# Attention and feed-forward block on eight cores: normalised tokens held in SBUF through the first slice, keys transposed pair by pair inside it

**Trace summary.** The page is one execution under the profiler, slowest core; times in us unless marked ns, Lnnn a source line. Parts: engine busy times, 40 slices in busy tenths (PEclk is TensorE's granted clock), DMA queues, the critical chain, the costliest instruction groups (busy, mean ns, idle before and its releaser), DMA issues.

```text
span 2522.8 us, 53911 instructions; the slowest of 8 cores (2506.5 to 2522.8 us)
## 1 busy us (share of the span) xinstructions
PE 2127.2 (84%) x19104; PEld 640.6 (25%) x19104; DVE 1467.7 (58%) x1910; ACT 2126.0 (84%) x2273; POOL 266.5 (11%) x250
## 2 busy tenths in 40 slices
PE   2444677777878999999989999999989999999397
PEld 1222222222222222222222222222222222222133
DVE  4554577777776777433358776332377675332693
ACT  1323899999998999899998998999989998999381
POOL 2322011111110000001000000010100000110200
PEclk8676899999999999999999999999999999999698
DMA  7998655556552222233232332333322222331134
GB/s 226 290 298 269 214 176 174 182 187 189 173 185 104 99 90 108 78 134 124 99 126 101 105 110 93 112 120 113 123 98 102 82 78 84 125 118 60 44 106 145
DMA packets 82353, 343.27 MB, mean 136 GB/s; under 512 B 8368, under 2 KB 28848, under 8 KB 67760
## 3 DMA queue, kind: packets, MB, share of 16 engines
q1 hardware_dynamic: 70064, 297.87, 35.0%
q0 software_dynamic: 12032, 41.95, 4.8%
HBM read 281.07 MB, written 58.72 MB: 135 GB/s over the span
## 4 chain that ended last, share of the span: by engine, by line
ACT 42%; PE 24%; DVE 14%; issue 11%; DMA 7%; ACTq 1%; DVEq 0%; POOL 0%; SPq 0%; POOLq 0%
ACT e L543 40%; PE aux L676 8%; PE sc L618 7%; PE nd L636 6%; DMA resid<-x_tok 5%; PE sm L645 2%; DVE st L305 2%; DVE den L360 2%; DVE tz L464 1%; DVE tc L292 1%; ACT kst L515 1%; ACTq L542 1%; DVE den L357 1%; DMA wl<-w_piece 1%; DVE ta L384 1%
## 5 line engine op out<-in xcount | busy, mean ns | idle before, releaser
L543 ACT ACTIVATE e<-sc 128x1024 bf16<-128x1024 f32 x2048 | 1979.6, 1023 | 119.9 <-PE sc L618 92.0
L618 PE MATMUL sc<-kb 64*128 64x512 bf16 x4096 | 805.5, 389 | 156.7 <-ACT e L543 138.2
L636 PE MATMUL nd<-e,vb 128*32 128x512 bf16 x8192 | 638.9, 389 | 4.8 <-DVE num L344 2.9
L618 PEld LDWEIGHTS sc<-kb 64*128 64x128 bf16 x4096 | 207.0, 92 | 979.9 <-issue 979.9
L645 PE MATMUL sm<-e,ones 128*32 128x512 bf16 x4096 | 403.4, 384 | 0.0
L676 PE MATMUL aux<-xq,w1t 128*128 128x512 bf16 x1024 | 295.2, 392 | 63.1 <-DVE ta L394 26.4
L676 PE MATMUL aux<-hq,w2t 128*128 128x512 bf16 x1024 | 279.5, 383 | 1.6 <-DVE hq L465 1.2
L412 DVE TENSOR_SCALAR ta<-aux,b2q 128x512 f32<-128x512 f32 x24 | 18.0, 749 | 289.8 <-PE aux L676 289.8
L636 PEld LDWEIGHTS nd<-e,vb 128*32 128x32 bf16 x8192 | 124.5, 94 | 241.2 <-issue 241.2
L598 PE MATMUL tp<-ident,vst 128*128 128x128 bf16 x512 | 55.9, 276 | 138.3 <-DVE vst L318 137.9
L344 DVE COPY num<-nd 128x512 f32<-128x512 f32 x32 | 22.1, 691 | 243.7 <-PE sm L645 243.7
(11 more groups left out here) (82 smaller groups left out, 1480.8 us busy)
## 6 DMA issues: line engine op xcount, KB each, us to landing
kb<-Kd SPq DMA_DIRECT2D x32, 2048.0 KB, 9.0
vb<-Vd SPq DMA_DIRECT2D x32, 2048.0 KB, 11.6
resid<-x_tok SPq DMA_DIRECT2D x16, 2048.0 KB, 16.8
wl<-w_piece SPq DMA_DIRECT2D x64, 512.0 KB, 4.2
w1t<-w1q SPq DMA_DIRECT2D x128, 256.0 KB, 2.6
w2t<-w2q SPq DMA_DIRECT2D x32, 1024.0 KB, 5.8
Vd<-vst POOLq DMA_DIRECT2D x16, 1024.0 KB, 15.9
Kd<-kst SPq DMA_DIRECT2D x16, 1024.0 KB, 10.6
```

The lines of the kernel that those rows point to most:

```text
L543: a.activation(t["e"][k % NE], t["sc"][k % 2], AF.Exp, bias=t["shift"], scale=1.0).then_inc(S["exp"], 1)
L618: ins = te.matmul(t["sc"][k % 2][:, h * SW:(h + 1) * SW], kb[rows, kt * 128:(kt + 1) * 128], kb[rows, s * SW:(s + 1) * SW], start=True, st ...
L636: te.matmul(t["nd"][c:c + 32, :], vb[:, kt * 128 + c:kt * 128 + c + 32], e[:, h * SW:(h + 1) * SW], start=(kt == 0), stop=(kt == NKT - 1), ...
```

**Timings so far.**

| what | value |
| --- | --- |
| time, median of 3 executions | 2523.53 us |
| the profiled execution's own time | 2524.34 us |
| its span on the slowest core | 2522.8 us |
| spans of the 8 cores | 2506.5 to 2522.8 us |
| TensorE busy (matmul) | 2127.2 us, 84% |
| ScalarE busy | 2126.0 us, 84% |
| VectorE busy | 1467.7 us, 58% |
| GpSimd busy | 266.5 us, 11% |
| HBM read, written | 281.07 MB, 58.72 MB |

**Task.**

```python
def attn(x):                                  # x: (2, 8192, 1024), 16 heads of 64
    xh = x.reshape(B, T, H, hd)
    x_centered = xh - jnp.mean(xh, axis=1, keepdims=True)   # mean over the tokens
    corr = jnp.einsum('bthd,bThd->bhtT', x_centered, x_centered)
    corr = jax.nn.softmax(corr, axis=-1)
    return jnp.einsum('bhtT,bThd->bthd', corr, xh).reshape(B, T, D)

x = x + attn(layernorm(x))
x = x + ffn(layernorm(x), w1, b1, w2, b2)     # 1024 -> 4096 -> 1024, operands and results
                                              # rounded to short floats, relu, fixed dropout mask
```

**Change tried.** The normalised tokens of all 8 pairs go into one SBUF buffer of 128 KB a partition (`vall`, seen by pair as `vres` and by token tile as `vkt`), written half by ScalarE and half by GpSimd; the buffers for tokens become three. The first stage transposes only pair 0, into `kb[0]`, and stores only the values of pair 7, whose place is partly taken by the weight pieces. Inside step n of the first slice (n = 0 to 6), TensorE transposes pair n+1, two tiles in each of the 32 phases, and VectorE evicts 8 tiles at a time from PSUM while it subtracts the mean. Values of the first slice are read from the resident buffer (pair 7 is loaded again). Keys, already centred, and values are stored to DRAM at the start of each step of the first slice, and slices 1 to 3 load them without a centring pass.

```diff
 def sync_program(sp, t, S):
     for g in range(NG):
-        if g >= 2:
-            sp.wait_ge(S["norm_d"], 2 * (g - 1))
-            sp.wait_ge(S["norm_p"], 2 * (g - 1))
-        sp.dma_start(out=t["xb"][g % 2], in_=t["x_g"][g]).then_inc(S[f"l_x{g % 2}"], 16)
+        if g >= NX:
+            sp.wait_ge(S["norm_a"], 2 * (g - NX + 1))
+            sp.wait_ge(S["norm_p"], 2 * (g - NX + 1))
+        sp.dma_start(out=t["xb"][g % NX], in_=t["x_g"][g]).then_inc(S[f"l_x{g % NX}"], 16)
         if g == 0:
             sp.dma_start(out=t["ident"], in_=t["identin"]).then_inc(S["l_c"], 16)
             sp.dma_start(out=t["b1q"], in_=t["b1f"]).then_inc(S["l_c"], 16)
             sp.dma_start(out=t["b2q"], in_=t["b2f"]).then_inc(S["l_c"], 16)
-        if g >= 2:
-            sp.wait_ge(S["kt_ev"], 4 * (g - 1))
-            sp.dma_start(out=t["Kd_g"][:, :, (g - 2) * SW:(g - 1) * SW], in_=t["kst3"][g % 2]
-                         ).then_inc(S[f"s_k{g % 2}"], 16)
-    for g in (NG - 2, NG - 1):
-        sp.wait_ge(S["kt_ev"], 4 * (g + 1))
-        sp.dma_start(out=t["Kd_g"][:, :, g * SW:(g + 1) * SW], in_=t["kst3"][g % 2]
-                     ).then_inc(S[f"s_k{g % 2}"], 16)
-    for par in range(2):
-        sp.wait_ge(S[f"s_k{par}"], 16 * (NG // 2))
-        sp.wait_ge(S[f"s_v{par}"], 16 * (NG // 2))
+
+    def store_k(p):
+
+        if p == 0:
+            sp.wait_ge(S["kcent"], 1)
+        else:
+            sp.wait_ge(S["kev"], 8 * p)
+        sp.dma_start(out=t["Kd"][p], in_=t["kb"][p % 2]).then_inc(S[f"s_k{p % 2}"], 16)
+
+    def store_v(p):
+        sp.dma_start(out=t["Vd"][p], in_=t["vres"][p]).then_inc(S[f"s_v{p % 2}"], 16)
 
     def load_kv(n):
-        if n >= 2:
-            sp.wait_ge(S["qk"], (n - 1) * NKT)
+
+        if n == NP:
+            for par in range(2):
+                sp.wait_ge(S[f"s_k{par}"], 16 * NP // 2)
+            sp.wait_ge(S["s_v0"], 16 * 4)
+            sp.wait_ge(S["s_v1"], 16 * 3)
+        sp.wait_ge(S["qk"], (n - 1) * NKT)
         sp.dma_start(out=t["kb"][n % 2], in_=t["Kd"][n % NP]).then_inc(S[f"l_k{n % 2}"], 16)
-        if n >= 2:
-            sp.wait_ge(S["av"], (n - 1) * NPH)
-        sp.dma_start(out=t["vb"][n % 2], in_=t["Vd"][n % NP]).then_inc(S[f"l_v{n % 2}"], 16)
+        sp.wait_ge(S["av"], (n - 1) * NPH)
+        sp.dma_start(out=t["vb"][(n + 1) % 2], in_=t["Vd"][n % NP]).then_inc(S[f"l_v{(n + 1) % 2}"], 16)
 
     def load_wpiece(j):
...
-    load_kv(0)
+    sp.wait_ge(S["s_v7"], 16 * NG)
     for s in range(NS):
         for p in range(NP):
             n = s * NP + p
-            if n + 1 < NPAIR:
+            if s == 0:
+                store_k(p)
+                if p < 7:
+                    store_v(p)
+                if p == 1:
+
+                    sp.wait_ge(S["s_v0"], 16)
+                    sp.wait_ge(S["av"], NPH)
+                    sp.dma_start(out=t["vb"][0], in_=t["Vd"][7]).then_inc(S["l_v0"], 16)
+            if NP <= n + 1 < NPAIR:
...
         g.wait_ge(S["rstd"], gr + 1)
         if gr >= 2:
-            g.wait_ge(S[f"s_v{par}"], 16 * (gr // 2))
-            g.wait_ge(S["tp"], 4 * (gr - 1))
+            g.wait_ge(S["norm_a"], 2 * (gr - 1))
+        g.tensor_tensor(t["nmr"][par], t["negm"][par], t["rs"][par], ALU.mult).then_inc(S["nmr"], 1)
         for j in (2, 3):
-            g.tensor_scalar(t["vst4"][par][:, :, j, :], t["xb4"][par][:, j],
+            g.tensor_scalar(t["vkt"][:, :, gr * 4 + j, :], t["xb4"][gr % NX][:, j],
                             t["negm"][par][:, j:j + 1], t["rs"][par][:, j:j + 1],
                             ALU.add, ALU.mult).then_inc(S["norm_p"], 1)
         g.wait_ge(S["norm_p"], 2 * (gr + 1))
-        g.wait_ge(S["norm_d"], 2 * (gr + 1))
-        g.dma_start(out=t["Vd_g"][:, :, gr * SW:(gr + 1) * SW], in_=t["vst3"][par]
-                    ).then_inc(S[f"s_v{par}"], 16)
+        g.wait_ge(S["norm_a"], 2 * (gr + 1))
+        g.dma_start(out=t["Vd"][7][:, gr * SW:(gr + 1) * SW], in_=t["vres"][7][:, gr * SW:(gr + 1) * SW]
+                    ).then_inc(S["s_v7"], 16)
...
-        v.wait_ge(S[f"l_x{par}"], 16 * (g // 2 + 1))
+        v.wait_ge(S[f"l_x{g % NX}"], 16 * (g // NX + 1))
         for j in range(4):
             for h in range(2):
-                n = own(v.bn_stats(t["st"][:, j, h, :], t["xb"][par][:, j * D + h * 512:j * D + (h + 1) * 512]))
+                n = own(v.bn_stats(t["st"][:, j, h, :], t["xb"][g % NX][:, j * D + h * 512:j * D + (h + 1) * 512]))
         done(n)
         if g >= 2:
             v.wait_ge(S["norm_p"], 2 * (g - 1))
+            v.wait_ge(S["norm_a"], 2 * (g - 1))
         for j in range(4):
             n = own(v.bn_aggr(t["mv"][par][:, j, :], t["st"][:, j, :, :]))
         done(n)
         v.tensor_scalar(t["negm"][par], t["mv"][par][:, :, 0], -1.0, None, ALU.mult).then_inc(S["stat"], 1)
-        v.wait_ge(S["rstd"], g + 1)
-        if g >= 2:
-            v.wait_ge(S[f"s_v{par}"], 16 * (g // 2))
-            v.wait_ge(S["tp"], 4 * (g - 1))
-        for j in (0, 1):
-            v.tensor_scalar(t["vst4"][par][:, :, j, :], t["xb4"][par][:, j],
-                            t["mv"][par][:, j, 0:1], t["rs"][par][:, j:j + 1],
-                            ALU.subtract, ALU.mult).then_inc(S["norm_d"], 1)
-    v.wait_ge(S["tp"], NKT)
+    v.wait_ge(S["tp"], NG)
     v.tensor_scalar(t["murow"], t["meanps"], 1.0 / T, None, ALU.mult).then_inc(S["murow"], 1)
     v.wait_ge(S["mups"], 1)
     done(own(v.tensor_copy(t["mu"], t["mups"])))
-
-    def center(n):
-
-        kb = t["kb"][n % 2]
-        v.wait_ge(S[f"l_k{n % 2}"], 16 * (n // 2 + 1))
-        v.tensor_scalar(kb, kb, t["mu"][:, n % NP:n % NP + 1], None, ALU.subtract).then_inc(S["kcent"], 1)
+    v.wait_ge(S["kt_ev"], NG)
+    v.tensor_scalar(t["kb"][0], t["kb"][0], t["mu"][:, 0:1], None, ALU.subtract).then_inc(S["kcent"], 1)
+
+    def keys(m):
+
+        q, f = m // 8 + 1, m % 8
+        v.wait_ge(S["ktp"], m + 1)
+        if f == 0 and q >= 2:
+            v.wait_ge(S["qk"], (q - 1) * NKT)
+            v.wait_ge(S[f"s_k{q % 2}"], 16 * (q // 2))
+        v.tensor_scalar(t["kb"][q % 2][:, f * 1024:(f + 1) * 1024], t["ktp"][m % 2], t["mu"][:, q:q + 1], None,
+                        ALU.subtract).then_inc(S["kev"], 1)
...
-    center(0)
     for s in range(NS):
         for p in range(NP):
             n = s * NP + p
@@ -432,8 +449,10 @@
                     evacuate(n - 1)
                 if i == 3 and n:
                     normalise(n - 1)
-                if i == 16 and n + 1 < NPAIR:
-                    center(n + 1)
+                if n < 7 and i % 4 == 0 and i:
+                    keys(n * 8 + i // 4 - 1)
+                if 1 <= n < 8 and i == 0:
+                    keys(n * 8 - 1)
...
+    def first_keys(g):
+
+        a.wait_ge(S["tp"], g + 1)
+        a.activation(t["kb"][0][:, g * SW:(g + 1) * SW], t["tp"][g % 2], AF.Copy).then_inc(S["kt_ev"], 1)
+
     for g in range(NG):
         par = g % 2
-
-        def keys(gr):
-            for j in range(4):
-                n = gr * 4 + j
-                a.wait_ge(S["tp"], n + 1)
-                if gr >= 2 and j == 0:
-                    a.wait_ge(S[f"s_k{gr % 2}"], 16 * (gr // 2))
-                a.activation(t["kst3"][gr % 2][:, :, j * 128:(j + 1) * 128], t["tp3"][n % 4], AF.Copy
-                             ).then_inc(S["kt_ev"], 1)
-
         a.wait_ge(S["stat"], g + 1)
+        if g >= 2:
+            a.wait_ge(S["norm_p"], 2 * (g - 1))
         a.activation(t["rs"][par], t["mv"][par][:, :, 1], AF.Ln, bias=t["eps"], scale=1.0
                      ).then_inc(S["act"], 1)
         a.wait_ge(S["act"], g + 1)
         a.activation(t["rs"][par], t["rs"][par], AF.Exp, scale=-0.5).then_inc(S["rstd"], 1)
+        a.wait_ge(S["rstd"], g + 1)
         if g:
-            keys(g - 1)
-        if g == NG - 1:
-            keys(g)
+            first_keys(g - 1)
+        a.wait_ge(S["nmr"], g + 1)
+        for j in (0, 1):
+            a.activation(t["vkt"][:, :, g * 4 + j, :], t["xb4"][g % NX][:, j], AF.Identity,
+                         bias=t["nmr"][par][:, j:j + 1], scale=t["rs"][par][:, j:j + 1]).then_inc(S["norm_a"], 1)
+    first_keys(NG - 1)
+    a.wait_ge(S["s_v7"], 16 * NG)
...
-    for n in range(NKT):
-        g, j = n // 4, n % 4
-        te.wait_ge(S["norm_d" if j < 2 else "norm_p"], 2 * g + j % 2 + 1)
-        if n >= 4:
-            te.wait_ge(S["kt_ev"], n - 3)
-        x = t["vst4"][g % 2]
-        for p in range(NP):
-            te.transpose(t["tp"][n % 4][:, p * 128:(p + 1) * 128], x[:, p, j, :], t["ident"])
-        for h in range(2):
-            ins = te.matmul(t["meanps"][:, h * 512:(h + 1) * 512], t["ones64"][:, 0:1], x[:, 4 * h:4 * h + 4, j, :],
-                            start=(n == 0), stop=(n == NKT - 1))
+    for g in range(NG):
+        if g >= 2:
+            te.wait_ge(S["kt_ev"], g - 1)
+        for j in range(4):
+            kt = g * 4 + j
+            te.wait_ge(S["norm_a" if j < 2 else "norm_p"], 2 * g + j % 2 + 1)
```

(97 more changed lines are left out.)

**Estimate beforehand.** The prediction took the first stage to be bound by DMA and the first slice by ScalarE. It summed 2523 - 110 (earlier first exp) + 25 (longer first-slice steps) = 2438 us, range 2400 to 2478 us.

**After the run.** New time over old: 0.9727, so faster.

The median went from 2525.86 us (4 executions) to 2459.8 us (4 executions). Without one slow execution of each kernel (2626.8 and 2665.5 us), the medians are 2523.5 and 2454.1 us, and the ratio is 0.9727, 95% interval 0.968 to 0.9773. The profiled execution took 2465.5 us with a span of 2464.0 us on its slowest core, core 0.

What follows compares the result with a forecast made beforehand.

Steps and rivals of the forecast that it cites:

- The first stage: First stage, DMA-bound: fewer bytes, 7 to 8 us a group, no key read-back; first exp near 150 us, 110 us earlier.
- The first slice: First slice: VectorE's added evictions, 1.3 us each, make steps 2 to 5 us longer, 25 us over seven.
- Slices 1 to 3: Later slices: they lose only centring that ran off the path, so no term in the sum.
- The way to no gain: First slice: evictions and weight pieces stretch seven steps by 16 us or more, time near 2525 us; within 2% 0.11.

**Why the prediction was right in its direction and range, and where its terms were off.**

The forecast was 2438 us, as 2523 less 110 for an earlier first exp plus 25 for longer steps in the first slice; the kernel took 2459.8 us. On the slowest cores of the profiles the sum reads 2523 - 122 + 48 + 16 = 2465 us, the 16 us being a tail at a lower granted clock that nothing ties to the change. So the range held in part by luck: the gain was put 12 us too low and the cost 23 us too low, and the two errors partly cancel.

**Main cause.** The first stage was bound by DMA, and the change takes 31 MB of its 67 MB away (33.5 MB of tokens in; before, 33.5 MB of keys and values out, now 2.1 MB). The first exp, the end of that stage, moved from 261 to 138 us. With the bytes of before put back as stores, and nothing else of the old stage, it moved back to 225.5 us; with half of them, to 173 us. How the other 35 us divide was not tried. In the traces, 21 us lay between the last key eviction and the first exp of the old stage, for a key store to land (7 us), the keys to be read back (10 us) and centred (2.4 us); in the changed kernel, where the keys of pair 0 are already in SBUF, it is 7 us, the centring still among them. The Trainium skill, page "DMA: Bandwidth & Descriptors", section "Issuing engines are not separate DMA queues", says that transfers run on the same 16 DMA engines whichever engine issues them; the runs agree, since stores issued by GpSimd delayed a stage whose loads are issued by SyncE.

**The first stage: forecast 110 us, measured 122.** The step was right, the size 12 us low. The forecast took 7 to 8 us a group, the bytes at 298 GB/s, and 150 us for the first exp. The groups came at 6.5 us (statistics of the first at 13.9 us, of the last at 111.4, 15 groups between), the DMA engines at 322 GB/s. The third buffer had a part in it: with two, the low traffic gives 176 us and leaves the DMA engines idle for a third of the time. So the buffer let the freed bandwidth be used. What three buffers give against two at the full traffic was not tried.

**The first slice: forecast 25 us, measured 48** on the slowest core and 39 between the medians of the eight cores. This is the term that was mis-sized, and its reason was wrong. The forecast blamed the time of the evictions of transposed keys that the change adds to VectorE, 1.3 us each by the copy of 512 f32 columns in 0.69 us. An eviction of 1024 bf16 columns took 0.746 us, 0.73 ns a column against 1.35. The page "VectorE: DVE Perf Modes" of the Trainium skill, section "What auto-detection actually checks", says that the engine takes a 2x mode if every tensor is 16-bit with step ±1; these evictions read and write bf16, and their time agrees.

With all evictions, transposes and stores in place and only the loads of two of a step's eight weight pieces moved ahead of its stores, the first slice took 487 us, as before the change (486), and the kernel 2410.2 us. So the 48 us come from the wait for weight pieces and from where it stands. The timeline of one step of the changed kernel (start, length, line, what ran, and in brackets the idle time before it and who ended it), SyncE's part and then VectorE's:

```profile
407.23 0.33 SPq L130 DMA_DIRECT2D Kd<-kb  x1
407.61 0.42 SPq L133 DMA_DIRECT2D Vd<-vall  x1
408.12 0.86 SPq L188 DMA_DIRECT2D xo<-x_own  x1
409.08 49.55 SPq L150 DMA_DIRECT2D wl<-w_piece  x8
```

```profile
418.58 0.75 DVE L342 TENSOR_SCALAR kb<-ktp,mu 128x1024 bf16<-128x1024 bf16 x1
427.69 1.22 DVE L300 SCALAR_TENSOR_TENSOR ta<-wl 128x1024 f32<-128x1024 f32 x1 [8.36 <-DMA wl<-w_piece]
...
432.29 0.75 DVE L342 TENSOR_SCALAR kb<-ktp,mu 128x1024 bf16<-128x1024 bf16 x1
```

The first piece is issued at 409.1 us behind 4 MB of stores, and VectorE, whose order is fixed, stands still for 8.4 us until it lands. The next eviction, whose transposes TensorE finished in this time, follows only at 432.3 us. The program gives the transposes two PSUM buffers; both are full, so TensorE stops, scores stop with it, and ScalarE stands idle, as the timeline of TensorE and then that of ScalarE show:

```profile
433.18 0.27 PE L656 MATMUL ktp<-ident,vall 128*128 128x128 bf16 x2 [2.68 <-DVE kb L342]
```

```profile
433.93 7.66 ACT L564 ACTIVATE e<-sc 128x1024 bf16<-128x1024 f32 x8 [2.25 <-PE sc L640]
444.28 1.02 ACT L564 ACTIVATE e<-sc 128x1024 bf16<-128x1024 f32 x1 [2.70 <-PE sc L640]
```

With two more of 0.9 us, ScalarE's gaps in this step come to 6.7 us, and the step takes 67.0 us against 59.5 to 59.9 in an undisturbed step of before: nearly all of the difference is there. VectorE was not overloaded, for it waited 4.5 us for transposes and 2.4 us for the sums in the same step. The length of the wait goes with the loss: from 200 to 600 us VectorE of core 0 waited 54.4 us for weight pieces and its ScalarE 40.7 us for scores, and on core 7, whose first slice was the shortest (510 us), it was 37.4 and 24.9 us.

TensorE's granted clock fell behind the stall: in this step it was 1.00 up to 433 us, 0.80 from 433 to 450 us and 1.00 after. How much of the 6.7 us that added is not shown. Over the first slice it was 0.95 to 0.97 on six cores and 0.86 and 0.87 on cores 2 and 3, against 0.99 to 1.00 before the change and 0.99 with the two pieces moved. It does not order the cores: core 3, at 0.87, took 520 us, and core 0, at 0.95, took 534.

A wait for weight pieces of much the same length stood there before the change, and cost nothing, because nothing that TensorE needed at that moment was behind it in VectorE's order:

```profile
518.79 1.23 DVE L286 SCALAR_TENSOR_TENSOR wy<-wl 128x1024 f32<-128x1024 f32 x1 [6.46 <-DMA wl<-w_piece]
```

In one step of before, where the wait grew to 9.3 us, it held up the evacuation of the sums, and ScalarE waited 3.8 us.

The forecast saw that wait, and counted it as something that stays; it missed that the change puts evictions behind it that TensorE's scores depend on. In the last step of the slice, which has no evictions, the late pieces (a wait of 15.2 us) held up VectorE's evacuation of the sums instead, and ScalarE stood idle for 6.7 us at the turn to the next slice.

**Slices 1 to 3: forecast no gain, measured none** (1596.5 us against 1596.9): the centring that went away there ran beside exp and off the path.

**The way to no gain that was named**, evictions and weight pieces stretching each step by 16 us until transposes stall TensorE and exp, was the right chain at less than half the size: 3 to 8 us a step on the slowest core, with one of 11.6 us.

**What to carry to other kernels.**

In a stage whose DMA engines are busy all the time, count its bytes first: keeping data in SBUF paid here by the bytes that no longer moved, and with them gone a third buffer was worth 38 us more. When work is moved onto an engine with a fixed order, look not only at its free time but at each wait in that order: a wait that was harmless turns into a stall of the bottleneck as soon as something that the bottleneck needs is queued behind it. A small transfer that an engine will wait for belongs ahead of large stores that nobody waits for; here two lines of order took the first slice of the slowest core from 534 to 487 us, and the kernel to 2410.2 us.

**What the runs showed of the hardware.**

VectorE's copy out of PSUM took 0.69 us for 512 f32 columns, and 0.746 us for 1024 bf16 columns with a subtraction: a time per column measured on f32 does not carry over to bf16.

GpSimd's normalisation of 1024 columns took 1.66 us (median) in the kernel before, where VectorE ran its own half of the normalisation beside it, and 1.18 us in the changed kernel, where ScalarE does that half. No run changes this alone. The same is seen in VectorE's rounding, in the kernel with weight pieces loaded first: operations that take 1.23, 0.69 and 1.23 us elsewhere took this long beside GpSimd's sums (timeline of VectorE, then of GpSimd):

```profile
457.26 1.98 DVE L302 SCALAR_TENSOR_TENSOR ta<-wl 128x1024 f32<-128x1024 f32 x1
459.35 1.34 DVE L307 TENSOR_SCALAR ta<-ta 128x1024 f32<-128x1024 f32 x1
460.79 2.10 DVE L308 SCALAR_TENSOR_TENSOR tb<-ta,wl 128x1024 f32<-128x1024 f32 x1
```

```profile
458.12 2.02 POOL L254 TENSOR_TENSOR psq<-resid 128x512 f32<-128x512 f32 x1
460.28 1.53 POOL L256 TENSOR_TENSOR accq<-accq,psq 128x512 f32<-128x512 f32 x1
```

With the values of all pairs stored in the first stage, loads of 2 MB issued by SyncE landed after 15.6 us (median, 20 to 120 us) while stores of 1 MB issued by GpSimd at the same time took 49.7 us: the two shared the DMA engines, but not evenly.
